# Where the row maxima of a windowed attention are spread onto their own columns: on VectorE behind the maximum, in place of GpSimd

## The edit

The tensor_tensor that writes `md` moves, with its operands unchanged, from GpSimd's program into `compact` on VectorE, right behind the reduction that writes `mx`. VectorE waits for its own reduction's semaphore, and for the matrix product that read the `md` of the piece before. GpSimd's `spread_max` and its calls go, and `compact` no longer waits for `md_ready` of the piece before.

```diff
-            def spread_max(g):
-
-                pool.wait_ge(max_ready, g + 1)
-                if g >= 1:
-                    pool.wait_ge(mt_ready, g)
-                n = blocks_of(g)
-                pool.tensor_tensor(view(md, 0, P, 0, [[K, n], [1, K]]),
-                                   view(mx, 0, P, 0, [[1, n], [0, K]]),
-                                   view(cst, 0, P, CONST_AT["i10"][0], [[0, n], [1, K]]),
-                                   ALU.mult).then_inc(md_ready, 1)
...
             for t in range(LAST_STEP + 1):
-                if piece_at(t - 1) is not None and t not in TAIL_AT[:B]:
-                    spread_max(piece_at(t - 1))
                 if t in TAIL_AT:
                     rstd(1 + TAIL_AT.index(t), (mv[:, 3:4], 1), P)
-                if t in TAIL_AT[:B]:
-                    spread_max(piece_at(t - 1))
...
             def compact(g):
 
                 dve.wait_ge(part0_ready, g + 1)
-                if g >= 1:
-                    dve.wait_ge(md_ready, g)
...
                 v.tensor_reduce(mx[:, 0:n], flat, AX, ALU.max).then_inc(max_ready, 1)
+                dve.wait_ge(max_ready, g + 1)
+                if g >= 1:
+                    dve.wait_ge(mt_ready, g)
+                v.tensor_tensor(view(md, 0, P, 0, [[K, n], [1, K]]), view(mx, 0, P, 0, [[1, n], [0, K]]),
+                                view(cst, 0, P, CONST_AT["i10"][0], [[0, n], [1, K]]), ALU.mult).then_inc(md_ready, 1)
```

## The program it belongs to

```python
qh = x16.reshape(B * N, k, nheads, headdim)            # k = 10, headdim = 32
scores = jnp.einsum('bihd,bjhd->bhij', qh, qh) / np.float32(np.sqrt(headdim))
attn = jax.nn.softmax(scores, axis=-1)
out = jnp.einsum('bhij,bjhd->bihd', attn, qh).reshape(B * N, k, total)
fused = out @ W_lin.T + b_lin
```

## The kernel as it stood

| what | value |
|---|---|
| median of 3 runs | 383.83 us (382.59 to 385.33) |
| the profiled execution's own time | 381.06 us |
| its span, first to last instruction | 379.3 us |
| PE busy | 255.4 us (67%) |
| DVE busy | 253.3 us (67%), 683 instructions |
| ACT busy | 91.6 us (24%) |
| POOL busy | 86.7 us (23%), 69 instructions |
| mean granted TensorE clock | 0.862 |

### Profiler output for the unedited kernel

How to read it: one execution, slowest core, us unless ns; L and a number is a source line. 1 busy time by engine, 2 the same in 40 slices (tenths; PEclk the granted TensorE clock), 3 DMA queues, 4 the chain that set the end, 5 groups by cost and what they waited for, 6 DMA issues and landing times. The chain is left out here.

```text
span 379.3 us, 8318 instructions
## 1 busy us (share of the span) xinstructions
PE 255.4 (67%) x3436; PEld 141.1 (37%) x3436; DVE 253.3 (67%) x683; ACT 91.6 (24%) x195; POOL 86.7 (23%) x69
## 2 busy tenths in 40 slices
PE   0300787057578777677678876989688853999783
PEld 0200236023264443453435653555454313343240
DVE  5988995734946659856597584977897734476133
ACT  1000264012532333433333242334033100010000
POOL 9500760520122331143310161311010001000000
PEclk9999998657967969899899699899699755899967
DMA  6500000183004333006530088530070520000000
GB/s 197 222 1 0 0 1 3 18 87 41 6 3 45 42 35 36 2 2 67 54 36 3 2 315 128 58 36 2 0 271 2 183 90 0 0 2 0 0 0 14
DMA packets 91505, 18.98 MB, mean 50 GB/s; under 512 B 89798, under 2 KB 89990, under 8 KB 90828
## 3 DMA queue, kind: packets, MB, share of 16 engines
q1 hardware_dynamic: 90796, 14.86, 21.7%
q10 hardware_dynamic: 672, 3.60, 2.5%
HBM read 12.69 MB, written 0.13 MB: 34 GB/s over the span
## 5 line engine op out<-in xcount | busy, mean ns | idle before, releaser
L1404 PE MATMUL v_ps<-qc,wv 128*128 128x512 f16 (+2 forms) x216 | 54.7, 381 | 8.7 <-DVE vt L927 7.3
L927 DVE STREAM_TRANSPOSE vt<-v_ps 128x512 f32<-128x512 f32 (+2 forms) x72 | 44.6, 643 | 3.4 <-PE v_ps L1404 2.1
L475 POOL TENSOR_TENSOR md<-mx,cst 128x440 f32<-128x440 f32 (+1 forms) x16 | 19.4, 1214 | 111.5 <-DVE mx L940 109.3
L938 DVE SCALAR_TENSOR_TENSOR sc<-s_ps,cst,sc 128x440 f32<-128x440 f32 (+1 forms) x32 | 21.3, 665 | 34.6 <-ACT sc L577 33.6
L377 POOL TENSOR_TENSOR qc<-fs,f 128x1320 f16<-128x1320 f32 (+1 forms) x12 | 34.7, 2896 | 26.7 <-ACT fs L548 26.7
L1430 PEld LDWEIGHTS z_ps<-px,vt 128*32 128x32 f32 (+1 forms) x1376 | 31.5, 131 | 22.3 <-issue 20.8
L1430 PE MATMUL z_ps<-px,vt 128*32 128x30 f32 (+1 forms) x1376 | 36.8, 216 | 4.4 <-ACT gc L569 2.0
L603 ACT ACTIVATE px<-pn,cst 128x440 f32<-128x440 f32 (+1 forms) x48 | 27.9, 649 | 17.7 <-DVE pn L970 17.7
L1368 PE MATMUL s_ps<-qc,qbd 128*128 128x30 f16 x688 | 20.2, 179 | 15.2 <-DMA qbd<-qc 15.2
L1368 PEld LDWEIGHTS s_ps<-qc,qbd 128*128 128x128 f16 x688 | 20.0, 99 | 24.6 <-issue 20.3
L1404 PEld LDWEIGHTS v_ps<-qc,wv 128*128 128x128 bf16 x216 | 17.4, 101 | 27.0 <-DVE vt L927 12.6
(11 more groups left out here) (274 smaller groups left out, 418.4 us busy)
## 6 DMA issues: line engine op xcount, KB each, us to landing
qbd<-qc SPq DMA_DIRECT2D x48, 88.0 KB, 3.7
gate_sb<-in_gate SPq DMA_DIRECT2D x1, 2496.0 KB, 9.0
qbd<-in_up SPq DMA_DIRECT2D x1, 2496.0 KB, 9.0
vt<-in_ffn2a SPq DMA_DIRECT2D x1, 2304.0 KB, 8.4
oh<-in_fuse ACTq DMA_DIRECT2D x1, 1792.0 KB, 7.2
qbd<-qc SPq DMA_DIRECT2D x16, 80.0 KB, 3.3
oh<-in_moe ACTq DMA_DIRECT2D x1, 1024.0 KB, 9.6
upgate_sb<-in_upgate SPq DMA_DIRECT2D x1, 512.0 KB, 3.4
```

The costliest lines, as they stand in the source:

```text
L475: pool.tensor_tensor(view(md, 0, P, 0, [[K, n], [1, K]]), view(mx, 0, P, 0, [[1, n], [0, K]]), view(cst, 0, P, CONST_AT["i10"][0], [[0, n] ...
L927: v.transpose(view(vt, 0, P, at, [[oc, n], [1, SLOT]]), v_ps[:, (c % 2) * 512:(c % 2) * 512 + n * SLOT]).then_inc(vt_ready, 1)
L938: link(v.scalar_tensor_tensor(flat, view(s_ps, 0, P, j * K, [[SLOT, n], [1, K]]), cst[:, m0 + j:m0 + j + 1], flat, ALU.mult, ALU.add))
L1404: last = mm(v_ps[:, (c % 2) * 512:(c % 2) * 512 + n * SLOT], wv[:, w:w + P], qc[:, o:o + n * SLOT], start=part == 0, stop=part == 2)
```

## Measured

Slower: a run takes 2.9% more time than it did.

| | before | after |
|---|---|---|
| median of 4 runs | 383.21 us (380.01 to 385.33) | 394.76 us (391.87 to 395.11) |
| profiled execution, and its span | 381.06 us, 379.3 us | 395.11 us, 393.0 us |
| DVE busy | 253.3 us | 269.4 us |
| POOL busy | 86.7 us | 67.4 us |
| mean granted TensorE clock of the profiled execution | 0.862 | 0.841 |

The ratio is 1.0294, with a 95% interval of 1.0243 to 1.0346: the kernel became slower by about 11 us, where 5 were forecast and 392.0 us was the upper end of the range. Medians are of all executions, while ratios leave out those in a second, slower state, over 1.5% above the fastest of the same kernel.

A forecast was written before the change was run, and what follows sets the result against it. It took the kernel to be bound by a once-per-step ring through VectorE's unbroken work. 11 x 0.6 = 6.6 us, less 1 us given back, less about 0.6 us partial slack: plus 5 us, so 388.8 us (386.0 to 392.0).

The forecast's parts named there:

- The change takes 1.25 us off an engine that has slack: On GpSimd, the 1.25 us spread ran beside VectorE's unbroken work, so TensorE's 1.84 us wait for it cost nothing.
- the ring of engines: Per-step cycle: scores, ScalarE's part, VectorE's compact and other work, subtract, exp, row sums, next scores; claimed to bound the kernel.
- eleven pieces: Of 16 pieces, those left without a VectorE wait or weight wait to hide the added operation: 11 x 0.6 = 6.6 us.
- less 1.6 us: Deductions from the 6.6 us: 1 us given back by the earlier product, about 0.6 us for partial slack.
- the 1 us that the earlier product was to give back: At the subtraction, two of four pieces where VectorE waits for TensorE's product might give back some 0.5 us each.
- the earlier product would be of no use to the subtraction: In the piece read, the product is done 0.65 us before VectorE reaches the subtraction, so TensorE's wait costs nothing.
- The way to 376 us: If TensorE's wait for the spread set the pace in 12 steps: 7.8 us off; faster by over 1%: chance 0.05.
- The wait for weights that was to hide one insertion: In one of the other 12 pieces, scores wait 2.67 us for their weights, hiding the operation added to VectorE there.

## Afterwards

### Why the prediction was wrong

The prediction said 388.8 us (386.0 to 392.0), slower; measured were 394.76 us. The direction was right, the size was half.

- **The main cause: two effects, and one of them was not seen.** GpSimd also makes windows (large differences that feed the attention), and the spread stood between them. When GpSimd is held back with a wait where the spread used to stand, its windows run into VectorE's small operations no more than before, and the kernel takes 388.7 us, a ratio to the kernel before of 1.0111 in place of 1.0294. So 1.8%, about 7 us, come from GpSimd's freed order together with what it sets off, and 1.1%, about 4 us, from the operation put into VectorE's program.
- **The step that failed: "The change takes 1.25 us off an engine that has slack".** Taking the spread off GpSimd was counted as nothing. But the spread also kept GpSimd waiting for the row maximum between two windows. Without it GpSimd runs one window more without a pause (two in 6.37 us instead of one in 3.88), just when VectorE has five tiny differences of 1 to 5 columns to make, and they end only with GpSimd's last one: at three of four places they take 7.10, 5.01 and 4.97 us in place of 4.98, 2.66 and 2.64. At the later ones VectorE's next softmax work, on which the ring of engines waits, follows right behind. The order alone, windows ahead of a spread that stays on GpSimd, makes the kernel slower by a ratio of 1.0125 (1.0065 to 1.0185). With every GpSimd window put behind the tiny operations these take 0.45 us, and the kernel, with the spread on VectorE as in the change, is no longer shown to be slower than the kernel before (ratio 1.0017, 0.9965 to 1.0070). The Trainium skill, page "SBUF — State Buffer", section "Who interferes with whom", says that a VectorE instruction with two SBUF inputs contends with a GpSimd instruction that reads SBUF. The traces agree: differences of a few columns with both inputs in SBUF took up to 2499 ns beside such an instruction and at most 169 ns without one.
- **The insertion was sized well.** The operation added to VectorE was put at 0.6 us in eleven pieces, less 1.6 us: 5 us. The trace has 0.65 us (1.18 less 0.53 us from the reduction to the next operation), and the kernel with the insertion and with GpSimd held back is 1.1% slower (0.7 to 1.5%), about 4 us. A second copy of the operation costs another 1.3%, about 5 us. Of the 1 us that the earlier product was to give back, 0.96 us shows at the first piece, whose subtraction comes that much earlier than before when GpSimd is held back.
- **That the earlier product would be of no use to the subtraction was right.** The product of TensorE that the subtraction needs now lies finished 1.97 us before VectorE comes to it in the piece that was read (191.31 and 193.28 us), where it was 0.65 us. The way to 376 us, if TensorE's wait for the spread had set the pace, did not open.
- **The wait for weights that was to hide one insertion hid more.** This wait, of one piece's score matmuls for the load of their weights, fell from 2.67 to 0.38 us in the changed kernel and took in most of the last lengthening of the tiny operations, 2.33 us.
- **Not settled: some 2 us.** The two ratios taken singly (1.1% for the insertion with GpSimd held, 1.25% for the order alone) add up to 2.4%, not 2.9%; their intervals allow either. A part goes with the granted clock. Of the executions that count in the ratios, those at 0.837 to 0.843 took 385.72 and 386.07 us for the kernel before, 389.87 and 390.04 us for the insertion with GpSimd held, 389.88 and 390.30 us for the order alone, and 394.75 to 395.11 us for the changed kernel: about 4, 4 and 9 us more than the kernel before, so that at this clock only about 1 us is left over. The one execution of the changed kernel at 0.857 took 391.87 us. These are few executions, and whether the new order makes the lower clock more frequent was not tried.

### What to carry to other kernels

Taking an instruction from an engine with slack also takes away the wait in front of it: look which instruction that engine does next, how much earlier it may now start, and what the bounding engine does at that moment. A VectorE operation on two SBUF operands of a few columns can cost as much as the GpSimd instruction beside it; look at the longest of its line, not at the median. When work is moved between engines, keep the order of the engine that it left by a wait in its place, and test that first: here one wait was worth about 7 of the 11 us.

### What the runs showed of the hardware

- GpSimd's windows took 2.5 us without VectorE's large difference beside them and 3.88 us with it (VectorE's takes 1.53 us either way, having started first). In the kernel before one window starts at 166.33 us, beside the difference from 166.28 to 167.81 us. It ends 2.40 us behind the end of that difference, nearly its whole length, so the two hardly overlapped: 3.88 - 2.53 = 1.35 us of waiting on GpSimd's side. On VectorE's side a tiny operation waited up to 2499 - 150 ns = 2.35 us for a window to end.
- Near the end of the attention a group of ten matmuls of TensorE (from 297.62 us in the kernel before, from 302.62 us with GpSimd held back) took 7.91 us before and 9.00 us with GpSimd held back; both kernels do the same work there. The rows are the stretches ahead of and at that group: from and to, length, busy time of TensorE, its weight loads, VectorE, ScalarE and GpSimd, then the granted clock as a share of full speed, and what the DMA moved. The kernel before:

```profile
284.00:294.00 10.00, 8.31 (x118) 4.82 (x118) 7.82 (x15) 3.87 (x9) 0.00 (x0) 1.00 0.01 2
294.00:306.00 12.00, 11.01 (x92) 3.92 (x88) 7.32 (x24) 1.01 (x3) 0.00 (x0) 0.70 0.57 211
```

  With GpSimd held back:

```profile
289.00:299.00 10.00, 8.30 (x131) 5.18 (x131) 7.82 (x15) 3.66 (x9) 0.00 (x0) 1.00 0.01 2
299.00:312.00 13.00, 12.01 (x78) 4.01 (x74) 6.91 (x24) 1.01 (x3) 0.00 (x0) 0.59 0.53 198
```

  In both kernels the granted clock was full (2.4 GHz) while TensorE was busy for 8.3 of 10 us, and then it fell. With GpSimd held back a larger part of the stretch was spent at the lower level (1.2 GHz), a mean of 0.59 in place of 0.70. The group's 9.00 - 7.91 = 1.1 us is a part of the 6.0 us by which that span is longer, and it is no work of VectorE.
